# GpSimd takes two element-wise steps from VectorE and ScalarE; early loads, the first index chunk and all engine orders are changed

## The diff under test

The scaling of x moves from VectorE to GpSimd, right behind the power, at all four layer norms; the rounding of the second layer's keys (k1high, 128x1024) moves from ScalarE to GpSimd. On SyncE's queue `negs`, `tables` and `beside` now go ahead of batch 1's context and x. The first index chunk has 352 columns and not 512 (as the last chunk of that weight had before), and GpSimd issues the first three index loads together ahead of its first power. The memsets of VectorE are turned around. All four orders are new: on TensorE batch 0's key and query projection and first key strips stand ahead of anything of batch 1 (the mask row aside) and ahead of the value projection, with more warm matmuls between (12 + 17, where there were 16 + 9), and the first lut step and the first scores follow. The diff, with the orders cut to their starts (GpSimd's is whole):

```diff
 
 
 DOWN_COLUMNS = (OC - 1) * T + T // 2
-CHUNKS = [(w, c, min(512, n - c)) for w, n in ((0, 2 * INTER), (1, 2 * INTER), (2, DOWN_COLUMNS)) for c in range(0, n, 512)]
+SHORT = 2 * INTER % 512
+CHUNKS = ([(0, 0, SHORT)] + [(0, c, 512) for c in range(SHORT, 2 * INTER, 512)]
+          + [(w, c, min(512, n - c)) for w, n in ((1, 2 * INTER), (2, DOWN_COLUMNS)) for c in range(0, n, 512)])
 NC = len(CHUNKS)
 
 
@@ the orders: the start of each @@
     "pe": """
-        warm.0.0@7 warm.1.0@7 warm.2.0@7 warm.3.0@7 warm.4.0@7 warm.5.0@7 warm.6.0@7 warm.7.0@7 warm.8.0@7 warm.9.0@7 warm.10.0@7 warm.11.0@7 warm.12.0@7
-        warm.13.0@7 warm.14.0@7 warm.15.0@7 spread.0.0@0 spread.1.0@1 projk.0.0@2 projk.1.0@0 val0.0.0@1 projq.0.0@2 val0.1.0@0 projq.1.0@1 warm.100.0@3
-        warm.101.0@3 selq0.0.0@2 selq0.0.1@0 warm.102.0@3 selk0.0.0@3 selk0.0.1@4 lut.0.0@2 maxp0.0.0@6 selk0.1.0@0 maxp0.0.1@4 selk0.1.1@3 maxp0.0.2@6
-        lut.0.1 maxp0.0.3@4 lut.0.2 maxp0.0.4@6 lut.0.3 maxp0.0.5@4 warm.103.0@0 warm.104.0@0 lut.1.0@3 turn0.0.0@2 maxp0.0.6@6 selq0.1.0@1 selq0.1.1@0
...
+        warm.0.0@7 warm.1.0@7 warm.2.0@7 warm.3.0@7 warm.4.0@7 warm.5.0@7 warm.6.0@7 warm.7.0@7 warm.8.0@7 warm.9.0@7 warm.10.0@7 warm.11.0@7 spread.0.0@0
+        spread.1.0@1 projk.0.0@0 warm.100.0@2 warm.101.0@2 warm.102.0@2 projq.0.0@1 warm.103.0@2 warm.104.0@2 warm.105.0@2 warm.106.0@2 selk0.0.0@0
+        projk.1.0@2 selk0.0.1@3 val0.1.0@0 selq0.0.0@1 selq0.0.1@4 val0.0.0@2 lut.0.0@5 maxp0.0.0@6 lut.0.1 lut.0.2 projq.1.0@4 maxp0.0.1@2 maxp0.0.2@6
+        warm.107.0@1 warm.108.0@1 warm.109.0@1 warm.110.0@1 warm.111.0@1 selk0.1.0@1 selk0.1.1@0 selq0.1.0@4 selq0.1.1@2 maxp0.0.3@6 lut.0.3 warm.112.0@3
+        maxp0.1.0@0 maxp0.1.1@6 maxp0.1.2@2 warm.113.0@4 warm.114.0@4 warm.115.0@4 warm.116.0@4 maxp0.0.4@0 turn0.0.0@4 maxp0.0.5@6 maxp0.0.6@0 lut.1.0@5
+        lut.1.1 lut.1.2 expp0.0.0@6 lut.1.3 expp0.0.1@0 lut.2.0@4 maxp0.0.7@6 expp0.0.2@2 lut.2.1 expp0.0.3@0 maxp0.1.3@6 maxp0.1.4@2 lut.2.2 turn0.0.1@5
...
     "act": """
-        load.0.0 placek.0.0 placeq.0.0 placek.0.1 gates.0.0 placek.0.2 takemrow.0.0 placeq.0.1 placeq.0.2 takemrow.1.0 khigh.0.0 value0.0.0 khigh.1.0
-        qhigh0.0.0 value0.1.0 mask.0.0 evq0.0.0 evk0.0.0 evq0.0.1 evk0.0.1 qhigh0.1.0 evk0.1.0 mask.0.3 evk0.1.1 mask.1.0 place.0.0 mask.1.3 evq0.1.0 evq0.1.1
-        mask.2.0 expp0.0.0 expp0.0.1 k1high.0.0 expp0.0.2 expp0.0.3 expp0.0.4 expp0.0.5 expp0.0.6 expp0.0.7 mask.2.3 expp0.1.0 expp0.1.1 place.1.0 expp0.1.2
...
+        load.0.0 placek.0.0 gates.0.0 placeq.0.0 placeq.0.1 takemrow.0.0 placeq.0.2 placek.0.1 placek.0.2 takemrow.1.0 khigh.0.0 qhigh0.0.0 evk0.0.0 mask.0.0
+        evq0.0.0 evk0.0.1 evq0.0.1 value0.0.0 khigh.1.0 qhigh0.1.0 value0.1.0 mask.0.3 evk0.1.0 evq0.1.0 evk0.1.1 evq0.1.1 mask.1.0 mask.1.3 place.0.0
+        mask.2.0 expp0.0.0 expp0.0.1 expp0.0.2 place.1.0 expp0.0.3 mask.2.3 mask.3.0 expp0.0.4 mask.3.3 expp0.0.5 place.2.0 expp0.0.6 expp0.0.7 expp0.1.0
+        expp0.1.1 mask.4.0 expp0.1.2 expp0.1.3 expp0.1.4 expp0.1.5 expp0.1.6 expp0.1.7 takex1.0.0 gelu.0.0 gelu.0.1 gelu.0.2 gelu.0.3 gelu.0.4 gelu.0.5
...
     "dve": """
-        blanks.0.0 kblank.0.0 ident16.0.0 stats.0.0 stats.1.0 ktake.0.0 scale.0.0 ktake.1.0 ramps.0.0 scale.1.0 negrows.0.0 maskany.0.0 qrest0.0.0
-        negplace.0.0 table.0.0 mask.0.1 negrows.1.0 mask.0.2 maxp0.0.0 maxp0.0.1 maxp0.0.2 maxp0.0.3 maxp0.0.4 shift0.0.0 qrest0.1.0 maxp0.0.5 add0.0.0
-        maxp0.0.6 maxp0.0.7 mask.1.1 shift0.0.1 maxp0.1.0 add0.0.1 maxp0.1.1 mask.1.2 maxp0.1.2 maxp0.1.3 shift0.1.0 mask.2.1 k1split.0.0 mask.2.2 add0.1.0
...
+        blanks.0.0 kblank.0.0 ident16.0.0 stats.0.0 negplace.0.0 negrows.0.0 ramps.0.0 ktake.0.0 maskany.0.0 table.0.0 qrest0.0.0 ktake.1.0 stats.1.0 mask.0.1
+        negrows.1.0 mask.0.2 maxp0.0.0 mask.1.1 maxp0.0.1 qrest0.1.0 maxp0.0.2 mask.1.2 maxp0.0.3 maxp0.1.0 shift0.0.0 maxp0.1.1 maxp0.0.4 add0.0.0 maxp0.0.5
+        maxp0.0.6 maxp0.1.2 mask.2.1 maxp0.0.7 mask.2.2 shift0.0.1 maxp0.1.3 add0.0.1 maxp0.1.4 shift0.1.0 maxp0.1.5 k1split.0.0 maxp0.1.6 maxp0.1.7 add0.1.0
+        shift0.1.1 mask.3.1 mask.3.2 add0.1.1 divide0.0.0 divide0.0.1 stats.0.1 k1split.1.0 mask.4.1 mask.4.2 router.0.0 divide0.1.0 divide0.1.1 stats.1.1
...
     "pool": """
-        qblank.0.0 ident.0.0 idx.0.0 vblank.0.0 pow.0.0 sblank.0.0 pow.1.0 idx.1.0 idx.2.0 sblank.0.1 krest.1.0 ones.0.0 krest.0.0 idx.3.0 place1.0.0 idx.4.0
-        idx.5.0 pow.0.1 idx.6.0 pow.1.1 bias.0.0 pow.0.2 qrest1.0.0 bias.1.0 pow.1.2 idx.7.0 qrest1.1.0 idx.8.0 pow.0.3 pow.1.3""",
+        qblank.0.0 ident.0.0 idx.0.0 idx.1.0 idx.2.0 pow.0.0 scale.0.0 ones.0.0 krest.0.0 vblank.0.0 sblank.0.0 sblank.0.1 pow.1.0 scale.1.0 krest.1.0 idx.3.0
+        place1.0.0 k1high.0.0 idx.4.0 idx.5.0 idx.6.0 k1high.1.0 pow.0.1 scale.0.1 pow.1.1 scale.1.1 bias.0.0 pow.0.2 idx.7.0 scale.0.2 qrest1.0.0 bias.1.0
+        idx.8.0 pow.1.2 scale.1.2 qrest1.1.0 pow.0.3 scale.0.3 pow.1.3 scale.1.3""",
 }
@@ -373,8 +375,8 @@
         def _(sp):
             sp.dma_start(mrow1[:, :, :], a["mrow"].unsqueeze(0)).then_inc(mrow1_loaded, 16)
             sp.dma_start(xin[:, 0, :], a["x"][0]).then_inc(x_loaded[0], 16)
-            sp.dma_start(ctx0[:, 1, :], a["ctx_2048"][1]).then_inc(ctx_loaded[1], 16)
-            sp.dma_start(xin[:, 1, :], a["x"][1]).then_inc(x_loaded[1], 16)
+            sp.wait_ge(blanks_set, 3)
+            sp.dma_start(negs[0:2, :], a["negs"]).then_inc(negs_loaded, 16)
             sp.dma_start(tables[:, :], a["tables"]).then_inc(tables_loaded, 16)
 
             entries = a["tables"][:, TABLES_AT["lut"]]
@@ -382,8 +384,8 @@
             sp.dma_start(beside[64:128, 1, :], entries[0:64, :]).then_inc(beside_loaded, 16)
             sp.dma_start(beside[0:96, 2, :], entries[32:128, :]).then_inc(beside_loaded, 16)
             sp.dma_start(beside[0:64, 3, :], entries[64:128, :]).then_inc(beside_loaded, 16)
-            sp.wait_ge(blanks_set, 3)
-            sp.dma_start(negs[0:2, :], a["negs"]).then_inc(negs_loaded, 16)
+            sp.dma_start(ctx0[:, 1, :], a["ctx_2048"][1]).then_inc(ctx_loaded[1], 16)
+            sp.dma_start(xin[:, 1, :], a["x"][1]).then_inc(x_loaded[1], 16)
             sp.dma_start(first[:, SOON_N:WV_END], a["first"][:, SOON_N:WV_END]).then_inc(wv_loaded, 16)
 
             sp.wait_ge(indices_loaded[1], 16)
@@ -420,7 +422,7 @@
                 L = LAYERS[i]
                 if name == "warm":
 
-                    pe.wait_ge(blanks_set, 2)
+                    pe.wait_ge(blanks_set, 1)
                     mm(free(name, b, k)[:, 0:T], warm[:, 0:128], warm[:, 0:T])
                 elif name == "spread":
 
@@ -605,7 +607,7 @@
 
                     act.dma_start(first[:, 0:SOON_N], a["first"][:, 0:SOON_N]).then_inc(soon_loaded, 16)
                     act.dma_start(ctx0[:, 0, :], a["ctx_2048"][0]).then_inc(ctx_loaded[0], 16)
-                    act.wait_ge(blanks_set, 1)
+                    act.wait_ge(blanks_set, 2)
                     nc.scalar.activation(blank[:, 1:2], blank[:, 0:1], ACT.Tanh)
                 elif name == "gates":
                     act.wait_ge(soon_loaded, 16)
@@ -648,11 +650,6 @@
                         src = bank("val0", b, 0)[:, 0:T].rearrange("p (s j u d) -> p s j u d", s=HALVES, j=4, u=4)[:, :, :, sub, :]
                         last = nc.scalar.copy(V[0][:, b, :, sub::4, L0.DH * sub:L0.DH * sub + L0.DH], src)
                     last.then_inc(values_ready[b], 1)
-                elif name == "k1high":
-                    act.wait_ge(k1_loaded[b], 16)
-                    if b > 0:
-                        act.wait_ge(k_in_place[1][b - 1], GROUPS)
-                    nc.scalar.copy(k1_high[:, :], k1_raw[:, :]).then_inc(k1_high_ready[b], 1)
                 elif name in ("expp0", "expp1"):
                     n = EXPS.index((name, b, k))
                     act.wait_ge(exp_scores_ready[b], L.pairs_before + k + 1)
@@ -710,15 +707,15 @@
                 i = int(name[-1]) if name[-1] in "01" else 0
                 L = LAYERS[i]
                 if name == "blanks":
+                    nc.vector.memset(warm[:, :], 0.0).then_inc(blanks_set, 1)
+                    nc.vector.memset(blank[:, :], 0.0).then_inc(blanks_set, 1)
+                    nc.vector.memset(negs[:, :], 0.0).then_inc(blanks_set, 1)
+                    nc.vector.memset(ones_row[:, :], 1.0).then_inc(blanks_set, 1)
 
                     nc.vector.memset(beside[0:32, 0, :], 0.0)
                     nc.vector.memset(beside[0:64, 1, :], 0.0)
                     nc.vector.memset(beside[96:128, 2, :], 0.0)
-                    nc.vector.memset(beside[64:128, 3, :], 0.0)
-                    nc.vector.memset(blank[:, :], 0.0).then_inc(blanks_set, 1)
-                    nc.vector.memset(warm[:, :], 0.0).then_inc(blanks_set, 1)
-                    nc.vector.memset(negs[:, :], 0.0).then_inc(blanks_set, 1)
-                    nc.vector.memset(ones_row[:, :], 1.0).then_inc(blanks_set, 1)
```

(58 more changed lines are left out.)

## The computation

```python
x = x + tanh(g_xattn[0]) * L0_xattn(layernorm(x), ctx, mask, mask, Wq, bq, Wk, bk, Wv, bv)   # 16 heads, masked
x = x + tanh(g_ffn[0])   * L0_ffn(layernorm(x), ...)     # top half of the 128 rows by score, 256 -> 1024 -> 256, gelu
x = x + tanh(g_xattn[1]) * L1_xattn(layernorm(x), ctx, ctx, gamma)                           # 8 heads, keys = values = ctx
x = x + tanh(g_ffn[1])   * L1_ffn(layernorm(x), lut, gate_idx, up_idx, down_idx)             # 256 -> 688 -> 256, silu(gate) * up
# L1_ffn's three weights are w = lut[idx]: 16 entries, indices of (688, 256), (688, 256), (256, 688)
```

## Baseline

| | before |
|---|---|
| median of 3 runs, us | 130.56 (128.69 to 130.57) |
| the profiled execution's own time, us | 129.04 |
| its span, slowest core (cores 126.2 to 127.3), us | 127.3 |
| PE busy | 116.3 us, 91% |
| DVE busy | 86.7 us, 68% |
| ACT busy | 88.1 us, 69% |
| POOL busy | 26.5 us, 21% |
| chain that ended last | PE 77%, ACT 10%, DMA 4% |

### Its profile

The page is one execution under the profiler, slowest core; times in us unless marked ns, Lnnn a source line. Parts: engine busy times, 40 slices in busy tenths (PEclk is TensorE's granted clock), DMA queues, the critical chain, the costliest instruction groups (busy, mean ns, idle before and its releaser), DMA issues.

```text
span 127.3 us, 3442 instructions; the slowest of 8 cores (126.2 to 127.3 us)
## 1 busy us (share of the span) xinstructions
PE 116.3 (91%) x1359; PEld 78.7 (62%) x1359; DVE 86.7 (68%) x173; ACT 88.1 (69%) x133; POOL 26.5 (21%) x60
## 2 busy tenths in 40 slices
PE   5913999995999999999999999998999999999991
PEld 4603877463445455555598997565555556997980
DVE  5155499999369849898798453899988954651221
ACT  4510899989462996899982443999999899750320
POOL 6972600107010010006006234221000040200000
PEclk9975699999559999999999999999999999999999
DMA  3799999899507537000630000044700000000101
GB/s 99 140 139 129 132 205 178 287 271 215 160 0 107 95 133 118 0 0 5 95 77 0 0 0 0 5 73 91 129 0 8 0 0 8 0 0 5 41 0 41
DMA packets 4886, 9.50 MB, mean 75 GB/s; under 512 B 899, under 2 KB 2949, under 8 KB 4870
## 3 DMA queue, kind: packets, MB, share of 16 engines
q0 software_dynamic: 1296, 4.26, 21.6%
q1 hardware_dynamic: 3286, 4.75, 14.2%
q10 hardware_dynamic: 288, 0.27, 0.7%
HBM read 13.28 MB, written 0.26 MB: 106 GB/s over the span
## 4 chain that ended last, share of the span: by engine, by line
PE 77%; ACT 10%; DMA 4%; SPq 4%; issue 2%; DVE 1%; ACTq 0%
PE psum L406 76%; ACT masks L695 5%; DMA first<-in_first 4%; ACT P L664 2%; ACT QT L637 1%; PE psum L540 1%; SPq L384 1%; ACT QT L639 1%; ACT wu L701 1%; DVE QT L829 1%; SPq L383 0%; SPq L382 0%; DVE att L890 0%; SPq L386 0%; SPq L378 0%
## 5 line engine op out<-in xcount | busy, mean ns | idle before, releaser
L695 ACT ACTIVATE masks<-idx,ramp_at 128x2048 bf16<-128x2048 bf16 (+2 forms) x18 | 32.9, 1840 | 0.5 <-PE psum L406 0.5
L811 DVE TENSOR_REDUCE mx<-psum 128x4 f32<-128x1024 f32 x24 | 28.9, 1221 | 5.6 <-PE psum L406 5.3
L664 ACT ACTIVATE P<-psum 128x1024 f32<-128x1024 f32 x24 | 23.4, 1026 | 7.6 <-PE psum L406 7.6
L406 PE MATMUL psum<-masks,table 128*32 128x512 bf16 (+2 forms) x432 | 25.6, 366 | 0.0
L406 PEld LDWEIGHTS psum<-masks,table 128*32 128x32 bf16 x432 | 10.8, 97 | 8.8 <-issue 0.7
L406 PE MATMUL psum<-P,V 128*32 128x256 f32 x192 | 13.8, 408 | 0.0
L406 PE MATMUL psum<-P,ones 128*32 128x256 f32 x192 | 12.5, 382 | 0.0
L805 DVE TENSOR_SCALAR masks<-idx,tables 128x2048 bf16<-128x2048 bf16 (+2 forms) x18 | 12.1, 697 | 0.0
L406 PE MATMUL psum<-KT,QT 26*128 26x256 f32 (+1 forms) x96 | 10.9, 335 | 1.0 <-ACT P L664 0.8
L941 POOL TENSOR_SCALAR rstd<-mv 128x1 f32<-128x1 f32 x8 | 2.3, 283 | 43.1 <-DVE mv L780 43.0
L938 POOL DMA_DIRECT2D idx<-in_indices x9 | 5.3, 587 | 28.0 <-ACT masks L695 18.2
(11 more groups left out here) (135 smaller groups left out, 187.0 us busy)
## 6 DMA issues: line engine op xcount, KB each, us to landing
idx<-in_indices POOLq DMA_DIRECT2D x6, 512.0 KB, 6.6
w<-in_L_ffn_w SPq DMA_DIRECT2D x2, 1024.0 KB, 11.9
k_raw<-in_k SPq DMA_DIRECT2D x2, 512.0 KB, 4.9
idx<-in_indices POOLq DMA_DIRECT2D x2, 352.0 KB, 7.6
V<-in_v SPq DMA_DIRECT2D x1, 512.0 KB, 14.9
idx<-in_indices POOLq DMA_DIRECT2D x1, 384.0 KB, 4.6
later<-in_later SPq DMA_DIRECT2D x1, 325.0 KB, 5.2
xin<-in_x SPq DMA_DIRECT2D x2, 128.0 KB, 3.7
```

The lines of the kernel that those rows point to most:

```text
L406: return nc.tensor.matmul(o, l, r, start=start, stop=stop, skip_group_check=True)
L664: nc.scalar.activation(P[:, n % PAIR_RING, :, :, :].rearrange("p u s t -> p (u s t)"), pair(name, b, k).rearrange("p u t -> p (u t)"), ACT ...
L695: nc.scalar.activation(to, index, ACT.Relu, bias=ramp_at[:, column:column + 1], scale=sign).then_inc(index_masks_ready["act"], 1)
L811: nc.vector.tensor_reduce(mx[i][:, b, 2 * k:2 * k + 2, :], pair(name, b, k).rearrange("p u (s t) -> p u s t", s=HALVES), AX.X, ALU.max, ne ...
```

## On the chip

The edit cost 6.1% of the run time.

| | before | after |
|---|---|---|
| median, us | 129.88 (128.69 to 130.57, 4 runs) | 137.71 (137.35 to 138.10, 4 runs) |
| ratio | | 1.061, 95% interval 1.051 to 1.072 |
| profiled execution's own time, us | 129.04 | 138.10 |
| its span, slowest core (all cores), us | 127.3 (126.2 to 127.3) | 136.3 (133.6 to 136.3) |
| PE, DVE, ACT, POOL busy, us | 116.3, 86.7, 88.1, 26.5 | 120.8, 83.3, 87.0, 39.3 |

The kernel became 6.1% slower. Some runs of the kernel before that stand beside the experiments fell into a slower state of the chip; ratios leave them out, the medians given do not. The page's lines in 40 slices (here of 3.41 us) show where the time went: TensorE is idle in slices 3 and 4, counted from 0, and its granted clock is at half in slice 2, ahead of that gap, and in slices 4 to 6.

What follows compares the result with a forecast made beforehand. The kernel was taken as bound by TensorE, busy 91% of the span, and where the change acts by what TensorE waits for. 130.56 - 4.7 (earlier table) + 0.3 (scaling) = 126.2 us, range 122.8 to 130.2 us.

Steps and rivals of the forecast that it cites:

- early work would fill the gap: TensorE, 6.90 to 11.67 us: value projection waits 4.76 us for first weights' last slice; batch 0's early loads fill it.
- the inputs of the lookup's table would land near 10 us again: Lookup's table: inputs asked for sooner, table at 12.9 us instead of 17.63, first lookup and scores 4.7 us earlier.
- the early index chunks could delay these loads: DMA: two 0.52 MB chunks, 7.8 us, delay tables and batch 1's inputs; 133.5 us; slower by over 2%: chance 0.11.
- the stretch from the first lookup on is pure work: 17.80 to 27.90 us: VectorE busy 9.82 of 10.10, ScalarE 9.38, TensorE 10.08; work, so it moves forward whole.
- The scaling on GpSimd: Scaling of x: 0.41 us on VectorE, about 0.52 on GpSimd; perhaps three places on the path, 0.3 us given back.
- The rounding of the second layer's keys: 1 us of rounding leaves ScalarE; nothing counted, though it may help if ScalarE, full around 28 us, releases TensorE.

## Review

### Why the prediction was wrong

It said 126.2 us (122.8 to 130.2), from a median of 130.56, and the kernel took 137.7 (129.9 before, by all four runs). The main cause is that GpSimd now issues three index chunks at once: put into the kernel before alone, this move cost 5.9 us (135.3 against 129.4), and taken out of the changed kernel alone it gave 4.3 us back (137.7 to 133.4).

- **That TensorE stands idle early, on a load, and that early work would fill the gap: right.** It had waited 4.76 us for the last slice of the first weights; after the change it works 2.91 us in that stretch.
- **That the inputs of the lookup's table would land near 10 us again, so that the table and the first lookup come 4.7 us earlier: this is the step that failed.** The landing time was taken from a trace where the second and third index chunks were issued only from 8.3 us on, and put under a kernel that issues all three by 4.5 us. `beside`, one of the inputs, was awaited until 15.38 us, and batch 1's context, issued 3 us later than before and behind `beside` in the queue, took 13.5 us to land instead of 3.9. From 4.5 to 13.5 us GpSimd's queue had 94.6% of the DMA engines' time and SyncE's 4.7%, with 0.01 MB moved. So the 4.7 us counted as gain were none: the table stood at 17.69 us (17.63 before), and the first lookup came 6.1 us later, at 23.91 against 17.79.
- **That the early index chunks could delay these loads had been named as the strongest way to a slowdown, which in all had a chance of 0.11.** The mechanism was right, the price too small. It was worked out from bytes: two chunks of 0.52 MB at 134 GB/s are 7.8 us of delay, of which 3 us would be lost beyond the gap, 133.5 us in all. Batch 1's context took 9.6 us longer from issue to landing. The small transfers ahead of it were served at the pace of the large ones' packets, about one 16-byte row for each 3.2 KB of indices. To issue `beside` sooner on SyncE's queue was no remedy: it was late even so, and with the old queue order and the early chunks the kernel took 139.3 us.
- **That the stretch from the first lookup on is pure work, as TensorE, VectorE and ScalarE are over 90% busy in it, and so moves forward whole: wrong as well, which the result alone could not show.** With the chunks later and GpSimd's memsets moved the first lookup starts 3.8 us earlier than in the original kernel (13.96 against 17.79 us), as forecast; yet batch 0's x1, the result of the first attention block, is transposed at 60.81 us against 60.76, and the time is 130.4 us, 0.9% above the original. About 1.9 us of the lead went in one mask on VectorE, 2.68 us under a memset of GpSimd where its like takes 0.74; from 17.8 to 27.9 us TensorE is then busy 7.11 us of 10.10 and VectorE 9.94, and TensorE waits for VectorE. The orders of both engines were new too, and what they cost apart from the stalls was not tried; the other 2 us of the lead stay open.
- **The scaling on GpSimd, taken as 0.52 us from a like instruction, took 1.22.** The error was large and cost nothing that shows: with the chunks issued later the kernel took 133.9 us with the scaling on VectorE and 133.4 with it on GpSimd.
- **The rounding of the second layer's keys, moved to GpSimd and counted as nothing, has a price on VectorE.** While GpSimd does it (1.04 us), VectorE's cast of the maxima takes 0.78 us in the changed kernel instead of the 0.20 of before, and this cast is on the chain that ended last. In the changed kernel:

```profile
32.79 1.04 POOL L947 CAST k_high<-k_raw 128x1024 fp32r<-128x1024 f32 x1
```

```profile
33.10 0.79 DVE mxw L815
```

  No run put the rounding back alone, so what it is worth in the whole is not shown.
- **Of the 7.8 us lost:** 4.3 come back with the chunks later, and 3.0 more with GpSimd's memsets out of the way of VectorE's small steps and the chunks issued at 8.8 us instead of 11.1; these two were not taken apart. In the changed kernel itself the memsets of `mxw` ran while VectorE was idle, waiting for `beside`; their price shows only once that wait is gone. A slowdown of 0.9% (0.5 to 1.3) is left of a change meant to save the whole gap. The new loads alone in the original kernel (SyncE's order, the short first chunk, VectorE's memsets turned around) made it 1.3% slower, 131.3 us.

### What to carry to other kernels

A landing time read from a trace holds only for the traffic of that trace: when a change issues large transfers earlier, price anew every small transfer in flight beside them, by packets and not by bytes alone, and keep the large ones back until the small ones on the path have landed. Compare the issue order of all queues together, since here the order within one queue did not protect from another. And when a wait is taken away, look at what the engines do in the time that it covered: here GpSimd's memsets were free behind a wait, and ahead of VectorE's chain of tiny steps a cast took 2.96 us instead of 0.18.
